# Coordinate sums of a compressed interaction network as two matmuls on the halves of TensorE's rows, and a group's fields turned, taken and spread at another place

**Profiler page.** One profiled execution on the slowest core, in us unless ns is written; L12 is line 12 of the kernel. 1 busy time (PEld: TensorE's weight loads), 2 busy tenths in 40 slices (PEclk: granted clock), 3 DMA queues, 4 the chain that ended last, 5 costly groups with the idle time before them and its releaser, 6 DMA issues.

```text
span 714.8 us, 11487 instructions
## 1 busy us (share of the span) xinstructions
PE 659.2 (92%) x2746; PEld 474.7 (66%) x2746; DVE 552.6 (77%) x1335; ACT 493.9 (69%) x1597; POOL 292.4 (41%) x274
## 2 busy tenths in 40 slices
PE   0368899999999999999999999999999999999998
PEld 0125567767677767677778767676768767677747
DVE  3035698989896698989895798989894898989920
ACT  3005687878785687878784777878783777779921
POOL 6732718667555418172727328182723022000000
PEclk9959999999999999999999999999999999999999
DMA  6233713323222121212121121211121020000000
GB/s 208 52 78 125 192 70 72 88 66 75 83 43 75 11 74 33 64 51 59 56 52 63 11 82 32 74 38 62 48 63 49 16 85 11 1 1 0 2 0 1
DMA packets 54174, 40.50 MB, mean 57 GB/s; under 512 B 35669, under 2 KB 38602, under 8 KB 53989
## 3 DMA queue, kind: packets, MB, share of 16 engines
q1 hardware_dynamic: 48997, 38.64, 17.2%
q0 software_dynamic: 5120, 1.29, 2.5%
HBM read 37.98 MB, written 1.94 MB: 56 GB/s over the span
## 4 chain that ended last, share of the span: by engine, by line
PE 55%; DVE 24%; issue 12%; POOL 3%; SPq 3%; DMA 2%; DVEq 1%; ACT 0%; POOLq 0%
PE x_ps L383 11%; DVE x L695 11%; PE bank L411 11%; DVE chain L716 10%; PE bank L413 10%; PE bank L412 10%; PE g_ps L434 5%; PE g_ps L424 3%; POOL emb L329 2%; SPq L270 2%; DVE terms L716 1%; DMA pairs<-x_scratch 1%; POOL pairs L221 1%; DVE chain L714 1%; PE turn_ps L368 1%
## 5 line engine op out<-in xcount | busy, mean ns | idle before, releaser
L563 ACT ACTIVATE terms<-bank,x_tokens 128x128 f32<-128x128 f32 x1472 | 451.8, 510 | 131.1 <-PE bank L413 121.8
L411 PE MATMUL bank<-w_high,x_high 128*128 128x512 f32 (+1 forms) x640 | 297.7, 465 | 13.8 <-DVE chain L716 10.3
L413 PE MATMUL bank<-w_high,x_low 128*128 128x512 f32 (+1 forms) x640 | 248.7, 389 | 0.0
L412 PE MATMUL bank<-w_low,x_high 128*128 128x512 f32 (+1 forms) x640 | 248.5, 388 | 0.0
L716 DVE SCALAR_TENSOR_TENSOR chain<-bank,x_tokens,chain 128x128 f32<-128x128 f32 x768 | 217.8, 342 | 36.8 <-PE bank L413 36.5
L221 POOL TENSOR_TENSOR pairs<-pairs,firsts 117x512 f32<-117x512 f32 (+1 forms) x105 | 134.7, 1291 | 262.4 <-DMA pairs<-x_scratch 261.4
L695 DVE TENSOR_REDUCE x<-terms 128x32 f32<-128x800 f32 x256 | 239.1, 975 | 0.0
L411 PEld LDWEIGHTS bank<-w_high,x_high 128*128 128x128 f32 x640 | 120.1, 188 | 75.5 <-DVE chain L716 30.9
L412 PEld LDWEIGHTS bank<-w_low,x_high 128*128 128x128 f32 x640 | 120.5, 188 | 38.4 <-issue 17.3
L329 POOL DMA_INDIRECT emb<-in_tables,ids_block x130 | 125.0, 962 | 29.9 <-issue 27.8
L413 PEld LDWEIGHTS bank<-w_high,x_low 128*128 128x128 f32 x640 | 120.0, 188 | 25.9
(11 more groups left out here) (43 smaller groups left out, 159.2 us busy)
## 6 DMA issues: line engine op xcount, KB each, us to landing
pairs<-x_scratch SPq DMA_DIRECT2D x96, 234.0 KB
firsts<-x_scratch SPq DMA_DIRECT2D x16, 234.0 KB
w<-in_w SPq DMA_DIRECT2D x4, 624.0 KB, 7.9
pairs<-x_scratch SPq DMA_DIRECT2D x32, 78.0 KB
w<-in_w SPq DMA_DIRECT2D x1, 2496.0 KB, 18.9
emb<-in_tables,ids_block POOLq DMA_INDIRECT x130
x_scratch<-emb SPq DMA_DIRECT2D x16, 72.0 KB, 2.3
w_top<-in_w_top SPq DMA_DIRECT2D x2, 512.0 KB, 13.1
```

What stands on the lines that cost most here:

```text
L411: nc.tensor.matmul(ps, high, w1_high[:, ws], start=True, stop=False)
L412: nc.tensor.matmul(ps, high, w1_low[:, ws], start=False, stop=False)
L413: nc.tensor.matmul(ps, low, w1_high[:, ws], start=False, stop=True).then_inc(s_y, 1)
L563: ins = nc.scalar.activation(terms[t % 2][:, :, ACT_FIELDS.index(i)], bank[k % RING][:, S * r:S * (r + 1)], ACT.Copy, scale=x0_tokens[t // ...
```

**Old kernel.**

- median of 3 runs: 718.72 us (717.35 to 721.56)
- the profiled execution, its time: 716.62 us
- the profiled execution, its span: 714.8 us
- PE busy: 659.2 us (92%), 2746 instructions
- DVE busy: 552.6 us (77%)
- ACT busy: 493.9 us (69%)
- chain that ended last: PE 55%, DVE 24%, issue 12%

**Computes.**

```python
for idx, s in enumerate([128, 128, 128]):
    w = weights[idx].reshape(39, fk, s)                 # fk = 39, 128, 128
    xk = jnp.einsum('bid,bjd,ijs->bsd', x0, xk, w) + biases[idx][None, :, None]
    outs.append(xk)
z = jnp.sum(jnp.concatenate(outs[1:], axis=1), axis=-1)   # sum over the 16 coordinates
h = jnp.concatenate([z, dense_ctx], axis=1)
h = jnp.maximum(h @ W_top1 + b_top1, 0.0)
h = jnp.maximum(h @ W_top2 + b_top2, 0.0)
y = h @ W_top3
```

**Patch.** The coordinate sum of a tile was one product over 128 tokens with 320 columns, 40 (39 fields and a one) for each of 8 rows. It becomes two, one over tokens 0 to 63 and one over tokens 64 to 127, with 160 columns each, since each half of the tokens holds 4 rows. The two write to two banks, so `g_ps` has two banks, and the fields in token order (`turn_ps`) and the last result (`y_ps`), which had a bank, move to the second. `spread` has 4 rows instead of 8, by a mask that is folded once at the start. As the turned fields now lie in a bank of the sums, the turn waits until ACT has copied the sum before, and the next sum waits until ACT and DVE have read the fields; turn, take and spread move to the second tile of a group, and so do the first layer-0 products (LAYER0_AT).

```diff
-G_COLS = (FIELDS + 1) * TILE_ROWS
+HALF_TOKENS = TILE // 2
+HALF_ROWS = TILE_ROWS // 2
+G_COLS = (FIELDS + 1) * HALF_ROWS
...
-LAYER0_AT = ((0, 9), (1, 1), (1, 3), (1, 9), (2, 1), (2, 3), (2, 8))
+LAYER0_AT = ((1, 3), (1, 5), (1, 8), (2, 1), (2, 3), (2, 5), (2, 8))
...
-SPREAD_AT = (2, 2)
+SPREAD_AT = (1, 2)
+TOKENS_AT = (1, 1)
...
-        spread = [sb(f"spread{n}", [P, GROUP_TILES, FIELDS + 1, TILE_ROWS]) for n in range(2)]
+        spread = [sb(f"spread{n}", [P, GROUP_TILES, FIELDS + 1, HALF_ROWS]) for n in range(2)]
+        half_mask = sb("half_mask", [P, HALF_ROWS])
...
-        turn_ps = pb("turn_ps")
-        g_ps = pb("g_ps")
-        z2_cols = g_ps[:, G_COLS:G_COLS + BLOCK_ROWS]
+
+        g_ps = ctx.enter_context(nc.psum_tensor("g_ps", [P, 2, 512], F32))
+        z2_cols = g_ps[:, 0, G_COLS:G_COLS + BLOCK_ROWS]
+        turn_ps = g_ps[:, 1, G_COLS:G_COLS + FIELDS * GROUP_TILES]
+        y_ps = g_ps[0:1, 1, :]
...
                     pe.wait_ge(s_spread, q)
+
+                    pe.wait_ge(s_gsb, (q - 1) * GROUP_TILES + 1)
...
-            def sum_coordinates(n, t):
+            def sum_coordinates(n, t, ahead):
 
                 u, q = n * TILES + t, n * GROUPS + t // GROUP_TILES
                 pe.wait_ge(s_x2, u * PIECES + 3 * PIECES)
                 pe.wait_ge(s_spread, q + 1)
                 pe.wait_ge(s_gsb, u + 1)
+                if t % GROUP_TILES == 0 and ahead:
+
+                    pe.wait_ge(s_tokens, q + 2)
+                    pe.wait_ge(s_spread, q + 2)
                 if t == TILES:
                     pe.wait_ge(s_z, n + 1 + 1)
-                nc.tensor.matmul(g_ps[:, 0:G_COLS], x2[t % 2][:, :],
-                                 spread[t // GROUP_TILES % 2][:, t % GROUP_TILES, :, :],
-                                 start=True, stop=True).then_inc(s_g, 1)
+                for h in range(2):
+                    ps = slice(HALF_TOKENS * h, HALF_TOKENS * (h + 1))
+                    mm = nc.tensor.matmul(g_ps[:, h, 0:G_COLS], x2[t % 2][ps, :],
+                                          spread[t // GROUP_TILES % 2][ps, t % GROUP_TILES, :, :],
+                                          start=True, stop=True)
+                mm.then_inc(s_g, 1)
...
-                nc.scalar.copy(g_block[:, :, at:at + TILE_ROWS],
-                               g_ps[:, 0:G_COLS].rearrange("p (i b) -> p i b", b=TILE_ROWS))\
+                nc.scalar.copy(g_block[:, :, at:at + TILE_ROWS].rearrange("p i (h b) -> p h i b", h=2),
+                               g_ps[:, :, 0:G_COLS].rearrange("p h (i b) -> p h i b", b=HALF_ROWS))\
                     .then_inc(s_gsb, 1)
...
+                    if (tile, q) == TOKENS_AT and ahead:
+                        take_tokens(*group_of(n, g + 1))
...
                 scale_banks(n, t, behind)
-                if ahead and tile == 1:
-                    take_tokens(*group_of(n, g + 1))
...
+            nc.vector.tensor_tensor(half_mask[:, :], row_mask[:, 0:HALF_ROWS], row_mask[:, HALF_ROWS:TILE_ROWS],
+                                    ALU.add).then_inc(s_half, 1)
...
                 nc.vector.tensor_tensor(
                     spread[g % 2][:, :, 0:FIELDS, :],
-                    turn_ps[:, 0:GROUP_TILES * FIELDS].rearrange("p (t i) -> p t i", i=FIELDS)[:, :, :, None]
-                    .to_broadcast([P, GROUP_TILES, FIELDS, TILE_ROWS]),
-                    row_mask[:, None, None, :].to_broadcast([P, GROUP_TILES, FIELDS, TILE_ROWS]), ALU.mult)\
+                    turn_ps.rearrange("p (t i) -> p t i", i=FIELDS)[:, :, :, None]
+                    .to_broadcast([P, GROUP_TILES, FIELDS, HALF_ROWS]),
+                    half_mask[:, None, None, :].to_broadcast([P, GROUP_TILES, FIELDS, HALF_ROWS]), ALU.mult)\
                     .then_inc(s_spread, 1)
```

More of the change, by code:

```diff
@@ L176, in dlrm_tower @@
         s_mask = sem("spread_masks_ready")
+        s_half = sem("half_mask_ready")
         s_ids_sum = sem("ids_with_base")
@@ L474, in top_rest @@
                     pe.wait_ge(s_h2, part * (TOP2 // P) + c + 1)
-                    mm = nc.tensor.matmul(turn_ps[0:1, cols], w_top3[:, c:c + 1], h2[:, c, cols],
+                    mm = nc.tensor.matmul(y_ps[:, cols], w_top3[:, c:c + 1], h2[:, c, cols],
                                           start=(c == 0), stop=(c == TOP2 // P - 1))
@@ L487, in _ @@
             for c in range(WARM_PRODUCTS):
-                nc.tensor.matmul(g_ps[:, :], w0_pair[:, 0, :], w0_pair[:, 0:512 // S, :], start=True, stop=True)
+                nc.tensor.matmul(g_ps[:, 0, :], w0_pair[:, 0, :], w0_pair[:, 0:512 // S, :], start=True, stop=True)
             for c in range(CHUNKS):
@@ L505, in behind @@
                     if k == SUM_AT and t >= 1:
-                        sum_coordinates(n, t - 1)
+                        sum_coordinates(n, t - 1, ahead)
                 layer1(n, t, behind)
@@ L516, in body @@
                     top_first(0)
-                    sum_coordinates(n, TILES - 1)
+                    sum_coordinates(n, TILES - 1, False)
                     top_rest(0)
@@ L547, in take_tokens @@
                 nc.scalar.copy(x0_tokens[g % 2][:, :, :],
-                               turn_ps[:, 0:FIELDS * GROUP_TILES].rearrange("p (t f) -> p t f", f=FIELDS))\
+                               turn_ps.rearrange("p (t f) -> p t f", f=FIELDS))\
                     .then_inc(s_tokens, 1)
@@ L595, in top_rest @@
                 act.wait_ge(s_m3, part + 1)
-                nc.scalar.copy(y_sb[:, cols], turn_ps[0:1, cols]).then_inc(s_ysb, 1)
+                nc.scalar.copy(y_sb[:, cols], y_ps[:, cols]).then_inc(s_ysb, 1)
             for s in (s_gsb, s_z, s_z1):
@@ L669, in _ @@
                                     w0_swap[0:FIELDS, FULL_CHUNKS, :], ALU.add).then_inc(s_w0, 1)
+            nc.vector.tensor_tensor(half_mask[:, :], row_mask[:, 0:HALF_ROWS], row_mask[:, HALF_ROWS:TILE_ROWS],
+                                    ALU.add).then_inc(s_half, 1)
+            dve.wait_ge(s_half, 1)
             for n in range(2):
                 for tile in range(GROUP_TILES):
-                    nc.vector.tensor_copy(spread[n][:, tile, FIELDS, :], row_mask[:, :]).then_inc(s_mask, 1)
+                    nc.vector.tensor_copy(spread[n][:, tile, FIELDS, :], half_mask[:, :]).then_inc(s_mask, 1)
             def split_w1(c):
```

**Effect.** The kernel now needs 1.2% more time.

The kernel took 726.84 us in the median of 10 runs (722.78 to 730.64), beside 716.57 us for the kernel before in 10 runs (716.07 to 724.65) of the same comparison: the ratio is 1.0125, with a 95% interval of 1.0091 to 1.016. It is slower by about 10 us.

What follows compares the result with a forecast made beforehand. PE was taken as the bound, with all 64 sums on its path: 719 - 8.6 (halves overlapping) - 5 (wait for DVE) is 705, plus 3 for switching rows gives 708 us, range 696 to 725.

Steps and rivals of the forecast that it cites:

- 3 us for switching: On PE around the coordinate sums: switching between whole and half rows was to add 3 us in all.
- the worse case: Dear switch on PE: 0.30 us overhead per sum, 0.70 us a sum, 10 us more, 729 us; slower had chance 0.18.
- The likeliest case: Whole kernel: faster, at 708 us, with 3 us allowed for switching rows; chance of faster 0.62.
- Halves side by side: Sums on PE: 17 us go if halves overlap wholly; expected only inner two of four records, 0.75 of time, 8.6 us less.
- The wait for DVE: PE's 10.3 us wait for DVE's chain: halved spread, moved off the third tile, was to give back about half, 5 us.

**Why the prediction was wrong.**

The prediction was a gain of 11 us, from 719 to 708 us; measured was a loss of 10, from 716.57 to 726.84. About 5 us of the loss come of the sums on half rows, and about 5 of a fall of PE's clock in the top layers, which runs without half rows in the sums have too.

**Main cause: going to half rows and back costs PE more than the halves save.** A coordinate sum held PE for 0.54 us as one product over 128 rows and for 0.66 us as two products over 64 rows. With the same two products and banks over all 128 rows it was 0.54 us again, so neither the second product nor the additional weight loads are to blame. Of the 0.66 us, 0.28 are the halves themselves, since a second pair in each sum added only that much, and 0.38 are the change of rows. The trace shows the weight loads there, which otherwise run ahead under the product before, start only when PE has come to the sum, and again only behind it; how much of the 0.38 us each of these makes is not shown. The 0.38 us are 24 us in 64 sums, paid to save 0.26 us of each, 17 us. (A quarter of the difference is hidden, as told below.)

**The step that failed: 3 us for switching.** The prediction saw the right row, the turn of the fields, whose four 39-row products cost 0.30 us more than their columns explain, and used it for the worse case alone (0.70 us a sum, 729 us if the wait on DVE stays). The likeliest case got 3 us in all, 0.05 us a sum, without a row that showed so little; measured was 0.38 us a sum. The worse case came close on the sum, 0.66 us, by two errors that offset each other: the halves cost 0.28 us in place of 0.40, and the change of rows 0.38 in place of 0.30. Its 729 us stood outside the range given (696 to 725), and that it came close to the time is luck: it counted all 64 sums, and about 5 us of the measured time are the clock's.

**Halves side by side: better than forecast.** The prediction feared that records in order leave only the inner two of four to overlap, 0.75 of the time. One half alone held PE for 0.66 us as well, and a second pair added 0.28 us where two halves in turn would have added 0.53, so the second half is free: the gain in columns is the full one, a factor of two. The Trainium skill says in TensorE: Matmul & The Clock Gate, Part 3, that matmuls on different row groups run at the same time; these runs agree for pairs of 64 rows in float32.

**The wait for DVE: 5 us were expected back, 0.7 came.** The spread did shrink, from 1446 to 799 ns, and left the third tile; yet PE waits 9.6 us for the chain, against 10.3. With the sum whole again at the new positions the spread took 1448 ns and the wait was 9.6 us too, and a group of four tiles took 37.39 us, against 37.36 before: neither the shorter spread nor its new place helped. Ahead of its chain DVE waited longer for PE's banks instead, 104.6 us after the change against 88.3 before. From the last layer-0 product in a group's third tile on PE has none to do, and DVE falls behind it until PE waits in the first tile of the next group, 0.63 us at one stretch before and 0.62 after. There DVE sets the pace: from the sum behind the fourth tile to the one behind that first tile are 8.38 us with a sum of 0.66 us (454.97 to 463.35 on the timeline), and 8.37 with one of 0.54 (451.75 to 460.12, the sum whole at the new positions). A dearer sum is hidden there as well: with the pair made twice a group took 0.82 us more, about three times 0.28, and this wait fell to 0.36 us. So only three sums of four count: 3 x 0.12 us in 16 groups are 6 us, as the groups of the trace show (37.75 against 37.36 us).

**What the prediction did not have: the clock of the top layers.** In the profiled execution after the change PE's granted clock fell to half in the first part of the top layers, which then took 14.16 us in place of 9.18. It is not brought by the half rows: with the sum whole again the profiled execution, of 723.00 us, had the same fall, and the first part took 14.08 us. It goes with the wait of PE ahead of these layers: with one thrown-away product in that wait the kernel after fell from 726.84 to 721.98 us, and the kernel before lay at 716.92, without the times above 719 us that it has otherwise. The wait does not bring it every time: the profiled execution before waited 1.10 us there and kept its clock. In the measured comparison eight of ten runs of the kernel before lay below 719 us, and one of ten runs of the kernel after at 722.78, the others at 726 or more; so about half of the 10 us is this fall, and 5 us remain with the wait filled in both kernels. Whether the change makes the fall likelier, or the comparison met it so by chance, is open: beside the experiments 19 of 31 runs of the unchanged kernel lay above 721 us.

**What to carry to other kernels.**

A pair of products on halves of the rows needs company: here one pair cost 0.66 us and two pairs 0.94, against 0.54 for one whole product and 1.08 for two, so that by these numbers halves pay only from two pairs on that follow each other without whole-row products between them. Price a change of rows by what such a change costs elsewhere in the same trace, and give it to the likeliest case. And before a gain is counted on every tile, look which tiles are paced by another engine; those give nothing back and charge nothing.

**What the runs showed of the hardware.**

- Two float32 products on 64 rows each, in two banks, run wholly side by side (160 columns each): 0.66 us with one or with both; a further pair adds 0.28 us.
- A stretch on half rows between products on whole rows costs 0.38 us beyond its columns; weight loads do not run ahead over the change (0.36 us of idle ahead of the first, 0.17 ahead of the one behind).
- PE's granted clock fell from 1.00 to 0.50 with PE busy: behind a wait of 1.18 us, in products that run on 16 and on 128 rows in turn, for about 10 us. It did so with the sums whole as well (a wait of 1.09 us), and not in every execution: the profiled one before kept 1.00 behind a wait of 1.10 us. With a layer-0 product (two records, 1.13 us together) in that wait it stayed full there, and the runs of both kernels drew together (721.36 to 723.71 and 714.77 to 718.98 us).
